# Four graph layers on one core: z1 and z2 rounded by ScalarE from PSUM, the score factor in q, the maximum negated at once, and an order of steps for each engine

## The diff under test

z1 and z2 are now read twice from PSUM by ScalarE: once into the rounded tile and once into the full one; VectorE's two copies of each are gone, and its subtraction is done in two halves. The factor ATT is multiplied into q (and its bias) where ScalarE moves q out of PSUM, and no longer in the exponential. The maximum is negated in the reduction itself, and the small instruction that multiplied it by -ATT (L1000) is gone. SCHEDULE becomes a dictionary with one list for each engine, and turns 0, 1, 16 and 17 have lists of their own.

```diff
-SCHEDULE = [
-    ("C", "x2_bias"), ("B", "gcn_3a0"), ("A", "att_t"), ("C", "mha_xt"), ("B", "gcn_3a1"), ("B", "x1_stats"),
-    ("C", "mha_qk"), ("B", "x1_norm"), ("A", "incidence"), ("A", "att_scores"), ("C", "mha_scores0"), ("C", "mha_max0"),
-    ("A", "att_v"), ("C", "mha_scores1"), ("A", "att_exp"), ("C", "mha_exp0b"), ("C", "mha_v0"), ("C", "mha_exp0a"),
-    ("C", "mha_max1"), ("C", "mha_div0"), ("C", "mha_v1"), ("A", "att_turn"), ("B", "x1_twice"), ("B", "hyper_x"),
-    ("A", "att_out"), ("C", "mha_max2"), ("B", "hyper_rest"), ("B", "hyper_up"), ("C", "mha_div1"), ("A", "att_res1"),
-    ("C", "mha_exp1b"), ("A", "x0_stats"), ("C", "mha_exp1a"), ("C", "mha_exp2a"), ("C", "mha_max3"), ("A", "x0_norm"),
-    ("A", "degrees"), ("B", "up_out0"), ("C", "mha_exp2b"), ("C", "mha_div2"), ("B", "up_out1"), ("C", "mha_turn0"),
-    ("A", "gram"), ("C", "mha_turn1"), ("A", "gram_scale"), ("B", "up_rest0"), ("B", "up_high"), ("C", "mha_exp3b"),
-    ("A", "gcn_ax"), ("C", "mha_ctx0"), ("A", "gcn_1"), ("C", "mha_div3"), ("C", "mha_wo0"), ("C", "mha_exp3a"),
-    ("C", "mha_turn2"), ("A", "gcn_2s0"), ("B", "up_rest1"), ("A", "gcn_2s1"), ("C", "mha_turn3"), ("B", "squares"),
-    ("B", "square_sum"), ("A", "gcn_2a"), ("C", "mha_ctx1"), ("B", "hyper_down0"), ("C", "x3_stats0"), ("C", "mha_wo1"),
-    ("A", "x0_bias"), ("B", "hyper_y0"), ("B", "hyper_down1"), ("C", "x3_stats1"), ("B", "hyper_y1"), ("A", "x_split"),
-    ("A", "gcn_3s0"), ("A", "gram_turn"), ("B", "hyper_out"), ("A", "x_rest"), ("B", "x2_stats"), ("C", "x3_norm1"),
-    ("A", "gcn_3s1"), ("B", "x2_norm"), ("C", "x3_norm0"),
-]
...
+TURN0 = {
...
+TURN1 = {
...
+SCHEDULE = {
+    "PE": [("B", "gcn_3a0"), ("A", "att_t"), ("C", "mha_xt"), ("B", "gcn_3a1"), ("C", "mha_qk"), ("A", "att_scores"),
+        ("C", "mha_scores0"), ("A", "att_v"), ("C", "mha_scores1"), ("C", "mha_v0"), ("C", "mha_v1"),
+        ("A", "att_turn"), ("B", "hyper_x"), ("A", "att_out"), ("B", "hyper_up"), ("A", "gram"), ("C", "mha_turn0"),
+        ("C", "mha_turn1"), ("A", "gcn_ax"), ("C", "mha_ctx0"), ("A", "gcn_1"), ("C", "mha_turn2"), ("C", "mha_wo0"),
+        ("A", "gcn_2s0"), ("A", "gcn_2s1"), ("C", "mha_turn3"), ("A", "gcn_2a"), ("C", "mha_ctx1"),
+        ("B", "hyper_down0"), ("C", "mha_wo1"), ("B", "hyper_down1"), ("A", "gram_turn"), ("A", "gcn_3s0"),
+        ("B", "hyper_out"), ("A", "gcn_3s1")],
+    "DVE": [("C", "mha_xt"), ("B", "gcn_3a1"), ("B", "gcn_3a0"), ("B", "x1_stats"), ("A", "incidence"),
+        ("B", "x1_norm"), ("C", "mha_scores0"), ("C", "mha_max0"), ("C", "mha_scores1"), ("A", "att_exp"),
+        ("C", "mha_div0"), ("C", "mha_max1"), ("C", "mha_max2"), ("A", "att_out"), ("B", "hyper_rest"),
+        ("A", "att_res1"), ("C", "mha_div1"), ("A", "x0_stats"), ("C", "mha_max3"), ("A", "x0_norm"),
+        ("A", "degrees"), ("C", "mha_div2"), ("C", "mha_turn0"), ("C", "mha_turn1"), ("A", "gram_scale"),
+        ("A", "gcn_ax"), ("B", "up_high"), ("C", "mha_ctx0"), ("A", "gcn_1"), ("C", "mha_div3"), ("C", "mha_wo0"),
+        ("C", "mha_turn3"), ("C", "mha_turn2"), ("C", "x3_stats0"), ("B", "square_sum"), ("C", "mha_ctx1"),
+        ("A", "gcn_2a"), ("B", "hyper_down0"), ("C", "mha_wo1"), ("B", "hyper_y0"), ("B", "hyper_down1"),
+        ("C", "x3_stats1"), ("B", "hyper_y1"), ("B", "hyper_out"), ("B", "x2_stats"), ("B", "x2_norm"),
+        ("C", "x3_norm0"), ("C", "x3_norm1")],
+    "ACT": [("C", "mha_xt"), ("A", "att_t"), ("C", "mha_qk"), ("A", "att_v"), ("C", "mha_exp0a"), ("A", "att_exp"),
+        ("C", "mha_exp0b"), ("C", "mha_v0"), ("C", "mha_v1"), ("A", "att_turn"), ("C", "mha_exp1a"), ("B", "hyper_x"),
+        ("C", "mha_exp1b"), ("C", "mha_exp2a"), ("B", "up_out0"), ("C", "mha_exp2b"), ("B", "up_out1"),
+        ("C", "mha_exp3b"), ("C", "mha_turn0"), ("C", "mha_turn1"), ("A", "gcn_ax"), ("C", "mha_exp3a"),
+        ("C", "mha_ctx0"), ("A", "gcn_1"), ("A", "x_split"), ("A", "gcn_2s0"), ("A", "gcn_2s1"), ("C", "mha_turn2"),
+        ("C", "mha_turn3"), ("B", "squares"), ("C", "mha_ctx1"), ("A", "gcn_2a"), ("A", "gcn_3s0"),
+        ("A", "gram_turn"), ("A", "gcn_3s1")],
+    "POOL": [("C", "x2_bias"), ("A", "att_t"), ("B", "x1_stats"), ("C", "mha_div0"), ("B", "x1_twice"),
+        ("C", "mha_div1"), ("A", "x0_stats"), ("C", "mha_div2"), ("B", "up_rest0"), ("C", "mha_div3"),
+        ("B", "up_rest1"), ("A", "x0_bias"), ("B", "hyper_down0"), ("C", "x3_stats0"), ("B", "hyper_down1"),
+        ("C", "x3_stats1"), ("A", "x_rest"), ("B", "x2_stats")],
+    "SP": [("B", "gcn_3a1"), ("A", "att_out"), ("A", "att_scores"), ("C", "mha_scores1"), ("A", "att_turn"),
+        ("C", "x3_norm1")],
+}
...
+TURN16 = {
...
+TURN17 = {
+    "PE": [("C", "mha_xt"), ("C", "mha_qk"), ("C", "mha_scores0"), ("C", "mha_scores1"), ("C", "mha_turn0"),
+        ("C", "mha_v0"), ("C", "mha_turn1"), ("C", "mha_ctx0"), ("C", "mha_wo0"), ("C", "mha_v1"), ("C", "mha_turn2"),
+        ("C", "mha_turn3"), ("C", "mha_ctx1"), ("C", "mha_wo1")],
+    "DVE": [("C", "mha_xt"), ("C", "mha_scores0"), ("C", "mha_max0"), ("C", "mha_max1"), ("C", "mha_scores1"),
+        ("C", "mha_div0"), ("C", "mha_max2"), ("C", "mha_div1"), ("C", "mha_turn0"), ("C", "mha_div2"),
+        ("C", "mha_max3"), ("C", "mha_turn1"), ("C", "mha_ctx0"), ("C", "mha_div3"), ("C", "mha_wo0"),
+        ("C", "mha_turn2"), ("C", "mha_turn3"), ("C", "x3_stats0"), ("C", "mha_ctx1"), ("C", "x3_norm0"),
+        ("C", "mha_wo1"), ("C", "x3_stats1"), ("C", "x3_norm1")],
+    "ACT": [("C", "mha_xt"), ("C", "mha_qk"), ("C", "mha_exp0a"), ("C", "mha_exp0b"), ("C", "mha_exp1b"),
+        ("C", "mha_exp1a"), ("C", "mha_exp2a"), ("C", "mha_exp2b"), ("C", "mha_turn0"), ("C", "mha_v0"),
+        ("C", "mha_turn1"), ("C", "mha_exp3a"), ("C", "mha_ctx0"), ("C", "mha_exp3b"), ("C", "mha_v1"),
+        ("C", "mha_turn2"), ("C", "mha_turn3"), ("C", "mha_ctx1")],
+    "POOL": [("C", "x2_bias"), ("C", "mha_div0"), ("C", "mha_div1"), ("C", "mha_div2"), ("C", "mha_div3"),
+        ("C", "x3_stats0"), ("C", "x3_stats1")],
+    "SP": [("C", "mha_scores1"), ("C", "x3_norm1")],
+}
...
-        def run(eng, steps, last_in_loop=NG - 1):
-            def turn(t):
-                order = DRAIN if isinstance(t, int) and t >= NG else SCHEDULE
-                for stage, name in order:
+        def run(eng, who, steps, last_in_loop=NG - 1):
+            def turn(t, order):
+                for stage, name in order[who]:
                     back = "ABC".index(stage)
                     if name in steps and not (isinstance(t, int) and not 0 <= t - back < NG):
                         steps[name](t - back)
-            for t in range(3):
-                turn(t)
+            turn(0, TURN0)
+            turn(1, TURN1)
+            turn(2, SCHEDULE)
             with eng.Fori(3, last_in_loop + 1) as t:
-                turn(t)
-            for t in range(last_in_loop + 1, NG + 2):
-                turn(t)
+                turn(t, SCHEDULE)
+            for t in range(last_in_loop + 1, NG):
+                turn(t, SCHEDULE)
+            turn(NG, TURN16)
+            turn(NG + 1, TURN17)
...
-                    pe.wait_ge(z1_rest, g + 1)
+                    pe.wait_ge(z1_rest, C * g + C)
...
-                    pe.wait_ge(z2_rest, g + 1)
+                    pe.wait_ge(z2_rest, C * g + C)
...
             def gcn_1(g):
                 for m in range(C):
                     act.wait_ge(z1_done, 2 * g + m + 1)
+                    act.activation(z_high[:, m, :], ps[:, m, :], ACT.Relu, bias=b_g1[:, m, :]).then_inc(z1_ready, 1)
+                for m in range(C):
                     act.activation(z1T[:, m, :], ps[:, m, :], ACT.Relu, bias=b_g1[:, m, :]).then_inc(z1_full, 1)
...
             def gcn_2a(g):
                 act.wait_ge(z2_done, g + 1)
+                for m in range(C):
+                    act.activation(z_high[:, m, :], ps[:, m, :], ACT.Relu, bias=b_g2[:, m, :]).then_inc(z2_ready, 1)
                 for m in range(C):
                     act.activation(z2T[:, m, :], ps[:, m, :], ACT.Relu, bias=b_g2[:, m, :]).then_inc(z2_full, 1)
...
-                    act.activation(qkT[:, m, :], ps[:, 4 + m, :], ACT.Identity, bias=b_qk[:, m, :]).then_inc(qk_ready, 1)
+                    act.activation(qkT[:, m, :], ps[:, 4 + m, :], ACT.Identity, bias=b_qk[:, m, :],
+                                   scale=ATT if m < C else 1.0).then_inc(qk_ready, 1)
...
-                    act.activation(pr[:, b, k, :], pr[:, b, k, :], ACT.Exp, bias=mx[:, b, 1, k:k + 1], scale=ATT,
+                    act.activation(pr[:, b, k, :], pr[:, b, k, :], ACT.Exp, bias=mx[:, b, k:k + 1],
                                    accum_out=den[:, b, 0, k:k + 1]).then_inc(exp_ready, 1)
...
+            dve.tensor_scalar(b_qk[:, 0:C, :], b_qk[:, 0:C, :], ATT, None, ALU.mult)
...
-            def z_parts(g, z, done, count, full, ready):
-                dve.wait_ge(done, count)
+            def z_rest(g, z, full, ready, rest_ready):
+                dve.wait_ge(ready, C * g + C)
```

(54 more changed lines are left out.)

## The computation

```python
x = _layernorm(x + _L0_gnn_ref(x, adj, ...), axis=-1)
x = _layernorm(x + _L1_gnn_ref(x, adj, ...), axis=-1)
x = _layernorm(x + _L2_gnn_ref(x, adj, ...), axis=-1)
x = _layernorm(x + _L3_gnn_ref(x, adj, adj, ..., 128), axis=-1)
# L0: query, keyt, value from x
weight = adj * jnp.exp(jnp.einsum('bqd,bkd->bqk', query, keyt))
out = jnp.einsum('bqk,bkd->bqd', weight / jnp.sum(weight, axis=2, keepdims=True), value)
# L1: three times, relu after the first two (z1 and z2)
support = jnp.einsum('bnf,fh->bnh', x, W)
out = jnp.einsum('bnm,bmh->bnh', adj, support) + b
# L2: H = (adj != 0), Dn and Be inverse degrees; up to 512, layer norm, down to 256
out = Dn * jnp.einsum('nce,neh->nch', H, Be * jnp.einsum('nce,nch->neh', H, xw)) + b
# L3: 8 heads of 32
scores = jnp.einsum('bhqd,bhkd->bhqk', q, k) * SCALE
attn = jax.nn.softmax(scores * (adj + adj)[:, None, :, :], axis=-1)
out = jnp.einsum('bse,fe->bsf', jnp.einsum('bhqk,bhkd->bhqd', attn, v), Wo) + bo
```

## The kernel as it stood

| what | value |
|---|---|
| time, median of 3 runs | 1173.01 us (1171.14 to 1173.45) |
| the profiled execution: its own time, its span | 1173.57 us, 1171.7 us |
| TensorE (PE) busy | 1056.6 us, 90% |
| VectorE (DVE) busy | 888.8 us, 76% |
| ScalarE (ACT) busy | 620.7 us, 53% |
| GpSimd (POOL) busy | 511.8 us, 44% |
| mean granted TensorE clock | 0.964 of full speed |
| ScalarE's Relu of z from PSUM, 128x512, one of two for each of z1 and z2 | 685 ns |
| VectorE's maximum of one graph's scores, L998, 128x1024 | 1210 ns |

### Profiler output for the unedited kernel

One profiled execution on the slowest core, in us unless ns is written; L12 is line 12 of the kernel. 1 busy time (PEld: TensorE's weight loads), 2 busy tenths in 40 slices (PEclk: granted clock), 3 DMA queues, 4 the chain that ended last, 5 costly groups with the idle time before them and its releaser, 6 DMA issues.

```text
span 1171.7 us, 23597 instructions
## 1 busy us (share of the span) xinstructions
PE 1056.6 (90%) x8368; PEld 936.2 (80%) x8368; DVE 888.8 (76%) x2391; ACT 620.7 (53%) x1867; POOL 511.8 (44%) x311
## 2 busy tenths in 40 slices
PE   5678989999998989999898989999898999987864
PEld 4577879897987979798797979798797979886754
DVE  3636777878787887878888787878788787888554
ACT  2233374746547374655637474654637464663624
POOL 1123446354445445444444535444544545443613
PEclk9789989999999999999999999999999999999987
DMA  5110010101010110101011010101011010100000
GB/s 207 46 37 19 28 37 28 56 1 63 18 59 21 45 36 18 63 0 63 18 45 36 27 54 0 64 16 63 18 38 43 22 59 0 36 0 18 10 19 18
DMA packets 14717, 42.35 MB, mean 36 GB/s; under 512 B 1760, under 2 KB 1760, under 8 KB 14432
## 3 DMA queue, kind: packets, MB, share of 16 engines
q1 hardware_dynamic: 14688, 41.97, 10.5%
HBM read 33.57 MB, written 8.39 MB: 36 GB/s over the span
## 4 chain that ended last, share of the span: by engine, by line
PE 71%; DVE 19%; issue 5%; ACT 2%; POOL 1%; DMA 1%; DVEq 0%; POOLq 0%; SPq 0%
PE ps L308 65%; DVE fT_rest L794 3%; PE ps L576 3%; DVE mx L998 2%; DVE gm L943 2%; DVE up_high L893 2%; PE ps L523 1%; DVE x L856 1%; DVE st L802 1%; ACT pr L712 1%; DVE x L813 1%; PE ps L392 1%; DVE pr L993 1%; DMA rows<-in_rows 1%; DVE prT L1008 1%
## 5 line engine op out<-in xcount | busy, mean ns | idle before, releaser
L1096 POOL TENSOR_TENSOR pr<-pr,den 128x1024 f32<-128x1024 f32 x64 | 121.4, 1899 | 305.4 <-DVE den L1004 305.4
L712 ACT ACTIVATE pr<-pr,mx 128x128 f32<-128x128 f32 x512 | 198.8, 396 | 18.7 <-DVE mx L1000 18.6
L1052 POOL TENSOR_TENSOR rstd<-var,neg_half 128x4 f32<-128x4 f32 (+1 forms) x80 | 71.6, 895 | 106.1 <-DVE var L808 106.1
L813 DVE TENSOR_SCALAR x<-x,mv,rstd 128x256 f32<-128x256 f32 x256 | 88.3, 408 | 32.3 <-POOL rstd L1052 32.3
L712 ACT ACTIVATION_READ_ACCUMULATOR pr<-pr,mx 128x1 f32 x512 | 99.5, 194 | 0.0
L802 DVE BATCH_NORM_STATS2 st<-x 128x6 f32<-128x256 f32 x256 | 91.3, 414 | 1.7
L1080 POOL TENSOR_TENSOR up_rest<-upT,up_high 128x1024 fp32r<-128x1024 f32 x32 | 76.1, 2380 | 31.3 <-DVE up_high L893 31.3
L993 DVE TENSOR_TENSOR pr<-ps,adjB 128x1024 f32<-128x1024 f32 x64 | 75.3, 1219 | 18.5 <-PE ps L308 18.5
L666 ACT COPY s_s<-ps 128x512 f32<-128x512 f32 x32 | 18.8, 587 | 122.7 <-PE ps L308 122.7
L308 PE MATMUL ps<-W_high,fT_high 128*128 128x256 f32 x256 | 74.1, 310 | 6.2 <-DVE fT_high L876 6.2
L308 PE MATMUL ps<-fT_rest,WupT_high 128*128 128x512 f32 x128 | 44.1, 450 | 38.4 <-DVE fT_rest L794 38.4
(11 more groups left out here) (187 smaller groups left out, 3292.3 us busy)
## 6 DMA issues: line engine op xcount, KB each, us to landing
xT<-in_xT SPq DMA_DIRECT2D x16, 512.0 KB, 3.3
x<-in_x SPq DMA_DIRECT2D x16, 512.0 KB, 3.2
out_x<-x SPq DMA_DIRECT2D x16, 512.0 KB, 2.8
adjA<-in_adj SPq DMA_DIRECT2D x16, 256.0 KB, 2.7
adjTA<-in_adjT SPq DMA_DIRECT2D x16, 256.0 KB, 2.7
adjB<-in_adj SPq DMA_DIRECT2D x16, 256.0 KB, 2.6
pr<-in_weights SPq DMA_DIRECT2D x1, 1286.0 KB, 5.7
qkT<-in_weights SPq DMA_DIRECT2D x1, 1024.0 KB, 12.8
```

The source lines that it names most:

```text
L712: act.activation(pr[:, b, k, :], pr[:, b, k, :], ACT.Exp, bias=mx[:, b, 1, k:k + 1], scale=ATT, accum_out=den[:, b, 0, k:k + 1]).then_inc( ...
L813: dve.tensor_scalar(t[:, b, :], t[:, b, :], mv[i][:, b, 0:1], rstd[i][:, b:b + 1], ALU.subtract, ALU.mult).then_inc(ready, 1)
L1052: pool.tensor_tensor(rstd[i][:, bs], var[i][:, bs], neg_half[:, bs], ALU.pow).then_inc(rstd_ready[i], len(pairs))
L1096: pool.tensor_tensor(pr[:, b], pr[:, b], den[:, b, 1, :].unsqueeze(2).broadcast_to([P, HEADS, P]), ALU.mult).then_inc(pr_ready, 1)
```

## Expected

The prediction took TensorE to bound the kernel. From 1173 us it took off 43 us for two vanished waits and 10 us at the ends, and added 10 us for new waits: 1130 us, range 1113 to 1150.

## Timing with the edit

New time over old: 0.961, so faster.

The changed kernel takes 1126.99 us (median; 1125.65 to 1128.04), the kernel before 1172.99 us on the same chip. The ratio is 0.961, with a 95% interval of 0.9593 to 0.9627: 46 us faster.

What follows compares the result with a forecast made beforehand.

Steps and rivals of the forecast that it cites:

- What bounds the kernel: In a full turn of 67.5 us TensorE is busy 64.20 us; its 3.3 us idle are nearly all two waits for rests.
- The reading of the held multiplication: On VectorE before the rest of gx, L1000 took 2.10 us, others 0.17 us; read as held up by GpSimd's 2.36 us addition.
- If both waits vanish, 14 full turns give back 43 us: TensorE's waits for the rests of gx (2.73 us) and ax (0.34 us) vanish: 14 x 3.07 = 43 us saved.
- such new waits: Full turns: every new order makes some waits of its own, taken as 0.7 us a turn, 10 us in all.
- Moving the third graph's maximum and the casts: VectorE: maximum (1.21 us) moves ahead of the attention output, four up_high casts (1.4 us) behind the rest of ax.
- The two ends: First turns: ScalarE writing rounded z saves about 4 of 6.2 us waited; drain: new lists save some 6 us.
- The strongest way to the other side: ScalarE's extra 2.7 us a turn delay copies TensorE awaits, old stalls stay: about 1187 us; slower by over 0.2%: chance 0.04.

## Looking back

### Why the time was right, and three steps of the sum were not

A "rest" below is what rounding leaves off the data; the third pass of a large product needs it, and TensorE waited for two such rests in every full turn.

**The main cause.** The kernel became 46 us faster mainly because VectorE's tiny multiplication of the maximum by the score factor is gone. Once in every full turn it was held up by a GpSimd addition that ran beside it (2.1 us in place of 0.17 us), just ahead of a rest that TensorE waited 2.73 us for. With this multiplication taken out and nothing else changed the kernel took 1129.6 us; with the multiplication kept and GpSimd's addition left out it took 1131.8 us; the whole change takes 1127.0 us, and the kernel before 1173 us. Everything else in the change together takes off another 2.6 us on top, with intervals that overlap (ratios 0.9623 to 0.9656 and 0.9593 to 0.9627), and not in the later full turns, which are 0.16 us longer than with the multiplication alone taken out (64.09 against 63.93 us), but in the first ones: turn 2 starts at 124.5 us in place of 128.5 us. The edits overlap, though: with the multiplication kept and all else changed the kernel takes 1145.8 us, so under the new orders the multiplication costs 19 us and no longer 42.

**What bounds the kernel: right.** TensorE was the bound and almost all its idle time in a full turn was two waits for rests, the long one in the hypergraph's up product.

**The reading of the held multiplication: right.** It was inferred from two instructions that ended together; the run without the addition shows it, since the other engine alone was changed and the multiplication fell back to 0.17 us.

**"If both waits vanish, 14 full turns give back 43 us": wrong as a step.** The two old waits did vanish, but the idle time of 12 full turns fell only from 40.0 to 18.0 us, since the new orders made a wait of 1.3 us a turn in another place. There one of VectorE's normalizations ends with a GpSimd addition and takes 2521 ns, where its kind takes 408 ns; that it makes the wait is read from the trace. The sum had allowed 0.7 us a turn for such new waits; they came to twice that. By the length of the turns in which the clock held, this gives 14 x 1.97 = 27.6 us, where the sum had 43 - 10 = 33 us. Moving the third graph's maximum and the casts wasn't needed either: without any move, taking out the multiplication left waits of 0.61 and 0.34 us.

**The clock: not in the sum.** Behind the wait of 2.73 us the granted clock fell to 0.50, 1.2 GHz, in 7 of 12 turns, and each fall cost 1.42 us. With the long wait gone it stays at 1.00 through all full turns, which gives 9.9 us in those 12 turns, and more in turn 2, where it had fallen for longer (a mean of 0.95). This filled the gap that the previous step left: the 14 full turns gave 41.8 us in all. The Trainium skill says, in "TensorE: Matmul & The Clock Gate", section "What's actually happening", that a gate grants the array's clock by how busy it has been lately; this case's traces agree as far as they go, since the falls in full turns came with waits of 2.7 to 2.9 us (though not with each of them) and none came behind waits of 0.6 to 1.3 us.

**The two ends: wrong.** The sum had 4 us from ScalarE writing the rounded z itself in the first two turns, and 6 us from the new lists of the drain. The first two turns did become 4.8 us shorter (124.5 against 129.3 us), but by their new lists: with the orders alone turn 2 starts at 123.8 us, and with the z edit alone at 129.8 us. TensorE's wait for the rounded z fell there from 6.2 to 3.2 us, but its wait for z's rest grew from 1.6 to 4.4 us, as the full z now comes behind the rounded one. The drain gave nothing: turn 16 is 2.4 us longer and turn 17 is 2.4 us shorter.

**The strongest way to the other side was real for one part.** It was that ScalarE's added passes over z delay copies that TensorE awaits, at about 1187 us. With only the z edit made, the kernel took 1190.3 us. ScalarE's exponentials come later, a full turn is 0.8 us longer (a new wait of 0.27 us is one part of it), and the clock then falls in every turn in place of 7 of 12. What made this part harmless is the rest: with the maximum edit and the new orders in place it gains 11 us (1138.0 to 1127.0 us). Without it VectorE's two copies of z1 take 2.02 us there beside a GpSimd subtraction, in place of 0.75 us, and TensorE waits for them.

So the time came out within 3 us of the forecast with too little allowed for new waits, a clock term missing and end terms that the runs don't bear out; that these errors cancelled is luck. The attribution to the orders was wrong too: alone they bring 14 us (1157.7 us), on top of the maximum edit alone they cost 8 us (1138.0 against 1129.6 us), and only the z edit needs them (1190.3 us without, 1145.8 us with them).

### What to carry to other kernels

Look for one VectorE instruction whose longest duration is many times its median, and for the GpSimd instruction that ends with it; if it stands ahead of what the bounding engine waits for, its held-up time can come back in every turn, however small its usual time (here 2.1 us a turn for an instruction of 0.17 us). Each reordering of engines can move such coincidences, so list the longest durations again after it. When a wait on TensorE goes, add what the clock lost behind it, and test the parts of a combined change one by one: their single effects here (-42, +19 and -14 us) sum to -37 us, and the whole is -46 us.

### What had not been expected of the hardware

A VectorE instruction on 128x8 elements was held for 2.1 us by a GpSimd instruction of 2.36 us that began 0.28 us earlier. A wait of 2.73 us in an otherwise 95% busy TensorE was followed by the half clock in 7 turns of 12, and a change that made the turn 0.8 us longer elsewhere made it 12 of 12; why the same wait costs the clock in some turns and not in others wasn't settled by a run of its own. Turns of either kind repeat within 0.03 us.
